# Second-attention values held in 32 bits where they are computed, and Q and K exchanged per batch of clip pairs

## The diff under test

V of a pair is computed straight in the block layout: tokens of one clip of the pair are the stationary operand, the weights of the even or the odd heads the moving one, and each result goes to its own half of the partitions; two products with a zero operand write the other blocks. V, and the transposed probabilities, are kept in 32 bits, so their low parts, the V scratch, its gathers and the clears of the three buffers go; GpSimd sets the sums' columns and the pads. The value product is one 32-bit product for each clip and two heads instead of three 16-bit ones for both clips. Q and K are computed, stored and gathered for the columns of batches of 2, 3 and 3 pairs instead of groups of two tiles; the scratch is laid out by batch, and the stack's rows stand 4 apart with a fourth row of zeros. Every engine's order and the placing of the 8 PSUM banks are new, and the counts of unread products too. The diff leaves out the orders of VectorE, ScalarE and GpSimd, TensorE's order ahead of the first attention's value products, the table of banks, and the scaling, which now takes both clips in one instruction.

```diff
+BATCH_COLS = [(PT * pairs[0], PT * (pairs[-1] + 1)) for pairs in BATCHES]
 HT = PMAX * PT
...
-        v2_room = sb("v2", [P, GROUPS * 2 * 2 * PMAX * V_RUN], F16)
+        v2_room = sb("v2", [P, NPAIR * 2 * 2 * HALF_HEADS * (HD + 1)])
...
+        def stacked(a):
+            n = BATCH_COLS[a][1] - BATCH_COLS[a][0]
+            first = (a // 2) * 2 * HEADS * HT
+            return qk3_flat[:, first:first + 2 * HEADS * n].rearrange("p (h n) -> p h n", h=2 * HEADS)
...
+            def clear_fourth_rows():
+
+                sp.wait_ge(p_tok, NTILE)
+                for first in (0, SLOT):
+                    rows = slice(first + SPREAD - 1, first + SPREAD * HD, SPREAD)
+                    to = qk3_flat[rows].bitcast(F32).rearrange("p (r c) -> p r c", c=FOURTH)
+                    sp.dma_start(to, bass.AP(zeros_in.tensor, zeros_in.offset, [[0, HD], [0, to.shape[1]], [1, FOURTH]])).then_inc(s_q3z, 16)
+
+            def in_scratch(a, part, first, pattern):
+
+                return bass.AP(scratch.tensor, scratch.offset + 2 * D * (part * TOK + BATCH_COLS[a][0]) + first, pattern)
 
             def qkw_part(g, part):
 
+                a, b = BATCH_COLS[g]
+                n = b - a
+                sp.dma_start(in_scratch(g, part, 0, [[n, P], [P * n, 3], [1, n]]), qk[:, part, :, a:b]).then_inc(s_qkw[part][g], 16)
...
             def stack(a, i, part, heads):
 
-                n = PT * len(BATCHES[a])
-                by_dim = scratch.rearrange("(d w) r n -> d w r n", d=HD)[:, heads, part, PT * BATCHES[a][0]:PT * BATCHES[a][0] + n]
-                rows = slice(SLOT * (a % 2) + i, SLOT * (a % 2) + 3 * HD, 3)
-                sp.dma_start(qk3[rows, a // 2, heads, 0:n], by_dim).then_inc(s_q3[a], 16)
+                n = BATCH_COLS[a][1] - BATCH_COLS[a][0]
+                width = n * (heads.stop - heads.start)
+                rows = slice(SLOT * (a % 2) + i, SLOT * (a % 2) + SPREAD * HD, SPREAD)
+                sp.dma_start(stacked(a)[rows, heads, :].rearrange("p h n -> p (h n)"),
+                             in_scratch(a, part, n * heads.start, [[2 * HEADS * n, HD], [1, width]])).then_inc(s_q3[a], 16)
 
             def stack_h(a):
-                for g in range(a + 1):
-                    sp.wait_ge(s_qkw[0][g], 16)
+                sp.wait_ge(s_qkw[0][a], 16)
                 stack(a, 0, 0, slice(0, 2 * HEADS))
                 stack(a, 1, 0, slice(0, HEADS))
                 stack(a, 2, 0, slice(HEADS, 2 * HEADS))
 
             def stack_l(a):
-                for g in range(a + 1):
-                    sp.wait_ge(s_qkw[1][g], 16)
+                sp.wait_ge(s_qkw[1][a], 16)
                 stack(a, 1, 1, slice(HEADS, 2 * HEADS))
                 stack(a, 2, 1, slice(0, HEADS))
-
-            def v2w(g):
-
-                sp.wait_ge(s_cvl, TPG * (g + 1))
-                whole = [t for t in range(g * TPG, (g + 1) * TPG) if TILES[t][1] == P]
-                sp.dma_start(v_scratch[P * whole[0]:P * (whole[-1] + 1), :].rearrange("(t p) e -> p t e", p=P),
-                             v2s[:, whole[0]:whole[-1] + 1].rearrange("p t s h l e -> p t (s h l e)")).then_inc(s_v2w[g], 16)
-                for t in range(whole[-1] + 1, (g + 1) * TPG):
-                    t0, n = TILES[t]
-                    sp.dma_start(v_scratch[t0:t0 + n, :], v2s[0:n, t].rearrange("p s h l e -> p (s h l e)")).then_inc(s_v2w[g], 16)
-
-            def place_v2(a):
-
-                for g in range(a + 1):
-                    sp.wait_ge(s_v2w[g], 16 * (1 + sum(n < P for _, n in TILES[TPG * g:TPG * (g + 1)])))
-                sp.wait_ge(s_pad, 16)
-                n = len(BATCHES[a])
-                for b in range(2):
-                    for odd in range(2):
-                        by_key = bass.AP(v_scratch.tensor, v_scratch.offset + (PT * BATCHES[a][0] + NT * b) * 2 * V_RUN + V_RUN * odd,
-                                         [[2 * V_RUN, V_ROWS], [PT * 2 * V_RUN, n], [1, V_RUN]])
-                        sp.dma_start(v2[SLOT * odd:SLOT * odd + V_ROWS, a, b, odd, 0:n].rearrange("p a h l e -> p a (h l e)"),
-                                     by_key).then_inc(s_v2[a], 16)
...
-            clear_v2()
-            o2_clear()
-            clear_p2T()
-            clear_pad()
+            clear_fourth_rows()
             qkw_h(0)
             qkw_l(0)
             stack_h(0)
             stack_l(0)
-            v2w(0)
             qkw_h(1)
             qkw_l(1)
-            place_v2(0)
             stack_h(1)
+            stack_l(1)
             qkw_h(2)
-            stack_l(1)
             qkw_l(2)
             stack_h(2)
-            v2w(1)
-            v2w(2)
             stack_l(2)
-            place_v2(1)
             store(0)
-            place_v2(2)
...
+                pool.wait_ge(s_wl, PARTS)
+                nc.gpsimd.memset(v2[:, :, :, :, :, HD:HD + 1], 0.0).then_inc(s_v2c, 1)
+                pool.wait_ge(s_v2c, 1)
+                nc.gpsimd.memset(v2[0:SLOT, :, :, 0, :, HD:HD + 1], 1.0).then_inc(s_v2c, 1)
+                nc.gpsimd.memset(v2[SLOT:P, :, :, 1, :, HD:HD + 1], 1.0).then_inc(s_v2c, 1)
+                pool.wait_ge(s_v2c, 3)
+
+            def none_():
+                nc.gpsimd.memset(none[:], 0.0).then_inc(s_none, 1)
+
+            def p2T_pads():
+
+                lows_done(pool, 1)
+                nc.gpsimd.memset(p2T[:, :, :, NT:SLOT], 1.0).then_inc(s_p2tz, 1)
...
-            def cvh(t):
-                n = TILES[t][1]
-                act.wait_ge(p_cv, t + 1)
-                copy(v2s[0:n, t, :, :, 0, 0:HD].rearrange("p s h e -> p (s h) e"),
-                     bank("cv", t)[0:n, 0:D].rearrange("p (h e) -> p h e", e=HD), VS / WS).then_inc(s_cvh, 1)
+            def cvh(p):
+                act.wait_ge(p_cv, p + 1)
+                if p == 0:
+                    act.wait_ge(s_v2c, 3)
+                copy(v2[:, p, :, :, :, 0:HD].rearrange("p b s j e -> p (b s j) e"),
+                     bank("cv", p)[:, 0:2 * D].rearrange("p (h e) -> p h e", e=HD), VS / WS).then_inc(s_cv, 1)
...
             def p2h(p):
                 act.wait_ge(p_p, p + 1)
-                if p == 0:
-                    act.wait_ge(s_p2tz, 16)
                 if p > 1:
                     act.wait_ge(p_pv, p - 1)
-                copy(p2T_used(p, 0), ps_p_used(p)).then_inc(s_p2h, 1)
+                copy(p2T_used(p), ps_p_used(p)).then_inc(s_p2T, 1)
...
-            def cvl(t):
-                n = TILES[t][1]
-                dve.wait_ge(s_cvh, t + 1)
-                if t == 0:
-                    dve.wait_ge(s_v2c, 2)
-                low(v2s[0:n, t, :, :, 1, 0:HD].rearrange("p s h e -> p (s h) e"),
-                    bank("cv", t)[0:n, 0:D].rearrange("p (h e) -> p h e", e=HD),
-                    v2s[0:n, t, :, :, 0, 0:HD].rearrange("p s h e -> p (s h) e"), VS / WS, s_cvl)
...
-            def p2l(p):
-                dve.wait_ge(s_p2h, p + 1)
-                nc.vector.tensor_tensor(p2T_used(p, 1), ps_p_used(p), p2T_used(p, 0), ALU.subtract).then_inc(s_p2l, 1)
...
             def qk1(g, c):
 
-                a, b = COLS[g]
+                a, b = BATCH_COLS[g]
                 if g == 0:
                     pe.wait_ge(s_wl2, LATE_LOW["qk"])
                 pe.wait_ge(s_x2l, TPG * (g + 1))
                              True, False, mov_tokens=True)
 
             def qk2(g, c):
-                a, b = COLS[g]
+                a, b = BATCH_COLS[g]
                 if g == 0:
                     pe.wait_ge(s_wl2, LATE_LOW["lora"])
                 pe.wait_ge(s_adl, g + 1)
                 split_product(bank("qk", 3 * g + c)[:, 0:b - a], [w_lora[:, part, P * c:P * (c + 1)] for part in range(2)],
                               [adT[:, part, a:b] for part in range(2)], False, True).then_inc(p_qk, 1)
 
-            def cv(t):
-                n = TILES[t][1]
-                if t == 0:
+            def cv(p):
+
+                if p == 0:
+                    pe.wait_ge(s_none, 1)
+                    pe.wait_ge(s_x2z, 2)
                     pe.wait_ge(s_wl2, LATE_LOW["v2"])
-                pe.wait_ge(s_adl, t // TPG + 1)
-                bank_free(pe, "cv", t)
-                dst = bank("cv", t)[0:n, 0:D]
-                deep_product(dst, lambda i: x2T[:, i, tile_cols(t)], lambda i: w_v2[:, i, :], True, False)
-                split_product(dst, [adT[:, part, tile_cols(t)] for part in range(2)],
-                              [w_lora[:, part, 2 * D:3 * D] for part in range(2)], False, True).then_inc(p_cv, 1)
+                pe.wait_ge(s_adl, BATCH_OF[p] + 1)
+                bank_free(pe, "cv", p)
+                blocks = bank("cv", p)[:, 0:2 * D].rearrange("p (b s e) -> p b s e", b=2, s=2)
+                for s in range(2):
+                    rows = slice(SLOT * s, SLOT * (s + 1))
+                    mm(blocks[rows, :, 1 - s, :], none[:], w_lora[:, 0, 0:D].rearrange("p (b e) -> p b e", b=2), start=True, stop=True)
+                for b in range(2):
```

(340 more changed lines are left out.)

201 lines of the change are left out of this document (74 added, 127 removed), and 26 rows, old and new, of the table RING.

## What the kernel has to compute

```python
def reference(x, ...):
    h = patches(x) @ W_tok.T + b                 # 128 clips, 46 tokens, 1440 -> 192
    n = layernorm(h)
    h = h + causal_attention(n @ Wq, n @ Wk, n @ Wv)      # one head of 192
    y = layernorm(h)
    probs = softmax(y @ W_gate.T + b_gate)       # 8 experts, the top 2 keep their weights
    lora = sum_over_top2(probs * (y @ A.T) @ B_lora.T) * 2.0
    q, k, v = split(y @ W_qkv.T + b_qkv + lora)  # 12 heads of 16
    o = softmax(q @ k.T / 4) @ v                 # within a clip, no mask
    return h + o @ W_proj.T + b_proj
```

## The kernel as it stood

| | us |
|---|---|
| median of 3 runs | 113.2 |
| lowest and highest | 111.82, 117.27 |
| the profiled execution | 111.55 |
| its span on the slowest core | 109.6 |
| TensorE busy | 93.6 (85%) |
| VectorE busy | 74.8 (68%) |
| ScalarE busy | 59.8 (55%) |
| GpSimd busy | 30.6 (28%) |

### Profiler output for the unedited kernel

One profiled execution on the slowest core, in us unless ns is written; L12 is line 12 of the kernel. 1 busy time (PEld: TensorE's weight loads), 2 busy tenths in 40 slices (PEclk: granted clock), 3 DMA queues, 4 the chain that ended last, 5 costly groups with the idle time before them and its releaser, 6 DMA issues.

```text
span 109.6 us, 2867 instructions; the slowest of 8 cores (107.1 to 109.6 us)
## 1 busy us (share of the span) xinstructions
PE 93.6 (85%) x1078; PEld 82.6 (75%) x1078; DVE 74.8 (68%) x203; ACT 59.8 (55%) x149; POOL 30.6 (28%) x77
## 2 busy tenths in 40 slices
PE   4965999899999999999989999598199509999991
PEld 4954998798989887889868989597187508998750
DVE  0055874798897968787898889895085606868931
ACT  4407830999687538795378353495135402498220
POOL 6930144074540221756185000000700000064000
PEclk9999999999999999999999999999976995569996
DMA  2989999999999446000004385269679847200121
GB/s 62 314 203 297 318 336 331 329 343 312 394 300 173 149 147 138 0 0 3 0 6 136 65 122 165 51 88 158 157 103 187 96 35 126 54 0 0 42 72 63
DMA packets 12961, 16.10 MB, mean 147 GB/s; under 512 B 4434, under 2 KB 9748, under 8 KB 12820
## 3 DMA queue, kind: packets, MB, share of 16 engines
q1 hardware_dynamic: 12948, 15.92, 56.9%
HBM read 13.62 MB, written 2.30 MB: 145 GB/s over the span
## 4 chain that ended last, share of the span: by engine, by line
PE 51%; DMA 23%; DVE 8%; SPq 8%; ACT 5%; issue 3%; POOL 1%; ACTq 0%; DVEq 0%; POOLq 0%
PE ps L1378 10%; DMA xs<-qk_scratch 7%; PE ps L1370 6%; DMA v<-w_tok_in 6%; PE ps L1371 6%; PE ps L1372 6%; DMA v_scratch<-v2s 5%; DMA qk_scratch<-qk 5%; PE ps L1611 4%; SPq L516 4%; PE ps L1580 3%; PE ps L1390 2%; PE ps L1568 2%; DVE xs L1015 2%; PE ps L1424 2%
## 5 line engine op out<-in xcount | busy, mean ns | idle before, releaser
L1370 PE MATMUL ps<-w_tok,xs 128*128 128x192 f16 (+1 forms) x66 | 16.3, 247 | 3.2 <-DVE xs L1015 2.2
L734 ACT ACTIVATE raw<-ps 46x192 f32<-46x192 f32 (+3 forms) x34 | 10.8, 356 | 12.2 <-PE ps L1604 7.4
L1372 PE MATMUL ps<-w_tok,xs 128*128 128x192 f16 (+1 forms) x66 | 16.2, 246 | 0.0
L1371 PE MATMUL ps<-w_tok,xs 128*128 128x192 f16 (+1 forms) x66 | 16.2, 246 | 0.0
L688 POOL TENSOR_TENSOR o<-raw,rc 46x192 f32<-46x192 f32 x10 | 5.1, 506 | 37.1 <-DVE rc L1201 36.6
L1015 DVE TENSOR_TENSOR xs<-raw,xs 128x512 f16<-128x512 f32 (+2 forms) x18 | 10.6, 622 | 5.8 <-ACT xs L734 5.8
L799 ACT ACTIVATE xn<-h,nb,rs 128x192 f32<-128x192 f32 (+3 forms) x24 | 10.5, 486 | 1.4 <-POOL nb L673 1.4
L1568 PE MATMUL ps<-xs 48*46 48x46 f16 (+1 forms) x192 | 4.8, 197 | 7.4 <-DMA xs<-qk_scratch 6.3
L1568 PEld LDWEIGHTS ps<-xs 48*64 48x64 f16 (+1 forms) x192 | 4.2, 114 | 8.7 <-DMA xs<-qk_scratch 6.8
L1181 DVE TENSOR_REDUCE mx<-ps 110x12 f32<-110x552 f32 x8 | 5.7, 729 | 7.1 <-PE ps L1568 7.0
L734 ACT ACTIVATE xs<-raw 128x512 f16<-128x512 f32 (+1 forms) x18 | 10.2, 605 | 0.5 <-DMA raw<-x 0.3
(11 more groups left out here) (147 smaller groups left out, 261.8 us busy)
## 6 DMA issues: line engine op xcount, KB each, us to landing
raw<-x SPq DMA_DIRECT2D x3, 768.0 KB, 13.5
v<-zeros_in SPq DMA_DIRECT2D x1, 1836.0 KB, 22.3
raw<-x SPq DMA_DIRECT2D x6, 256.0 KB, 8.3
late<-late_in SPq DMA_DIRECT2D x1, 1294.5 KB, 19.6
v<-w_tok_in SPq DMA_DIRECT2D x3, 384.0 KB, 6.9
xs<-qk_scratch SPq DMA_DIRECT2D x8, 103.5 KB, 4.5
early<-early_in SPq DMA_DIRECT2D x1, 800.0 KB, 10.1
o<-zeros_in SPq DMA_DIRECT2D x1, 768.0 KB, 27.0
```

What stands on the lines that cost most here:

```text
L734: return nc.scalar.activation(out_, in_, ACT.Copy, scale=scale)
L1370: mm(dst, stat[0], mov[0], start=start, stop=False)
L1371: mm(dst, stat[0], mov[1], start=False, stop=False)
L1372: return mm(dst, stat[1], mov[0], start=False, stop=stop)
```

## On the chip

The kernel now needs 5.8% more time.

The changed kernel takes 118.95 us (median of 4 runs) against 112.74 us before: a ratio of 1.058, 95% interval 1.042 to 1.074. It is slower by about 6%, where 108.7 us was forecast. Its profiled execution took 118.91 us, the span of its slowest core is 117.1 us (109.6 before).

What follows compares the result with a forecast made beforehand. The prediction took transfers and their issuing queue to bound the kernel where the change acts. From 113.2 us, 2 for earlier last scores and 3 behind them come off, 0.5 for slower value products goes on: 108.7 us, range 104.0 to 114.0.

Steps and rivals of the forecast that it cites:

- the second: Behind the scores of pair 5: less work and a new order save about 3 us, slower 32-bit value products give back 0.5.
- The first step: Up to the scores of pair 5: store and gather 5 us less, 3 us charged, so these scores start about 2 us earlier.
- The first attention stage: Start of the kernel, where the engines' order is new: reordered, and counted as even, with no gain or loss.
- Store and gather: Q and K transfers ahead of pair 5's scores: no queueing behind V and long contiguous gathers take 5 us off 12.3 us.
- V's products: TensorE ahead of the last Q and K products: about 1.5 us a pair, seven pairs 10.5 us against 2.6 us before.
- the sum charged 3 us: TensorE's added V work ahead of the last Q and K: 3 us beyond what the removed queueing of V gives back.
- The way to the other side: TensorE, 85% busy: 8 us more V products delay last Q and K, VectorE idles; 116 us, slower by over 2% at 0.21.

## Afterwards

### Why the prediction was wrong

The forecast was 108.7 us, a gain of 4.5 us; the kernel took 118.95 us. It was built of two steps: the last scores (those of clip pair 5) start 2 us earlier, and what follows them takes 2.5 us less.

The size of the second held. From the scores of pair 5 to the end of the span the kernel before took 109.6 - 90.35 = 19.25 us, the changed one 117.1 - 100.37 = 16.7 us, so 2.5 us less. Half of that is luck, as the kernel before ran this stretch in part at the lower clock (windows of its slowest core: us, busy us of PE, PEld, DVE, ACT, POOL, clock, DMA share, GB/s):

```profile
90.00:95.00 5.00, 4.65 (x105) 4.30 (x106) 3.48 (x5) 0.88 (x2) 0.00 (x0) 0.59 0.61 99
95.00:100.00 5.00, 5.00 (x71) 4.76 (x68) 3.25 (x7) 4.87 (x13) 2.03 (x4) 0.72 0.02 5
```

The clock is 0.59 and 0.72 in them. On the two of its cores (0 and 4) that were granted 1.00 there, the stretch took 17.9 to 18.0 us, 1.2 us more than as changed.

The first step failed by 12 us: the scores of pair 5 start 10.0 us later. It rested on three terms.

**The first attention stage was counted as even. This is the term that failed most, and the main cause of the measured outcome: with the engines' new order the first batch of Q and K leaves 9.75 us later.** The forecast put the term at nothing and gave no reason. With all the new operations run in the old order of the engines, with the old unread products and the old places in PSUM, the kernel took 108.9 and 109.5 us in two of its runs (111.6 us as the median of all four), 9.8 us (7.4 us) less than as changed. The new order takes nearly all token products first, then the whole first attention, and only then the second norm, where the old one has the second norm of the first tiles ahead of the last tiles' attention. The end of that stage moves by less than 2 us (the last transpose at 62.4 us in the mean of the cores against 60.6 us before, and with the fewer unread products of before at the start it is 60.8 us). What moves is its first result: Q and K of the first batch leave at 67.4 us instead of 57.7 us on the slowest cores, and with those fewer unread products still at 64.9 us in the mean of the cores. TensorE's list is fixed, so its scores of pair 0, which stand in it before the last Q and K products, start at 77.9 us and not at 67.9 us, and those last products end at 81.1 us instead of 71.5 us.

In means of the eight cores, the loss can be laid out in three stretches, bounded by the first store of Q and K and by the scores of pair 2, which wait for their gathered stack in both kernels (us):

| | before | changed | new operations, old order |
|---|---|---|---|
| first store leaves | 57.6 | 66.5 | 58.0 |
| from it to the scores of pair 2 | 21.8 | 20.5 | 22.9 |
| from these to the end | 29.1 | 27.1 | 25.3 |

The late first store, 8.9 us, is more than the whole loss. Of what the old order gives back, 8.5 us lie ahead of the first store, the middle takes 2.4 us more, and 1.8 us come behind.

**Store and gather were to take 5 us less. The stores got slower and used up most of it.** The new scratch has rows of 368 and 552 bytes. A store of 207 KB took 7.3 us where one of 192 KB took 3.0 us before. With rows padded to 384 and 576 bytes and nothing else changed the kernel took 113.2 us, 5.7 us less; padded to 400 and 560 bytes it took 118.6 us. The new batches and their layout alone, put into the kernel before, raised it from 112.3 to 116.7 us. The gain of the long gathers was real but small, 3.6 us against 4.5 us. From the first store to the scores of pair 2 the slowest cores of the two kernels need the same, 79.19 - 57.67 = 21.5 us before and 89.06 - 67.42 = 21.6 us after, although the queue no longer carries any V; in the mean of the cores it is 21.8 us and 20.5 us. With the padded rows it is 17.0 us in the mean, so about the 5 us of the forecast were there to be had, and the rows' length took most of them. The kernel before already had a sign of it: its two big stores of V, 204 KB in rows of 816 bytes, took 6.0 to 6.9 us on the eight cores, and those of Q and K, 192 KB in rows of 512 bytes, 2.7 to 3.3 us.

The Trainium skill, in "DMA: Bandwidth & Descriptors", section Specifications, gives 512 bytes as the least transfer for the full rate, with a read-modify-write below. By that rule the batches of 552 bytes should have been quick, and the padded one of 384 bytes slow. The runs show the reverse. Rows of 552 bytes took 7.3 us for 207 KB. In the old order rows of 384 bytes took 2.1 us for 144 KB, and rows of 368 bytes 4.3 us for 138 KB:

```profile
qk_scratch<-qk SPq DMA_DIRECT2D x2, 138.0 KB, 4.3
```

In the new order the same padding brought less there, 3.4 to 4.0 us on the eight cores against 4.2 to 4.8 us. The measurement decides: here 512 bytes is no border, and whether the rows are whole numbers of 64 (or of 32) bytes matters.

**V's products were to take 1.5 us a pair.** They took 0.83 us (two pairs in 1.65 us), so seven pairs are 5.8 us and not 10.5 us. The price of 0.42 ns a column was read from products of 46 columns (24 in 0.48 us), each of which needs about as long, 20 ns, as one of 96 columns (ten in 0.21 us). The two halves of V's heads go to different halves of the output partitions, with 64 stationary columns each. The Trainium skill, in "TensorEngine Tiling (Array Packing)", section Key Properties, says that different tiles work in parallel, and the trace agrees, since products of 184 columns, with 128 stationary ones, follow each other every 0.08 us in it, and 96 columns at that pace would need about 40 ns (an estimate). This error pointed the other way, and 5.8 us against the 2.6 us of four tiles before is 3.2 us more, where the sum charged 3 us: here a charge that was not worked out from the 10.5 us met the measured one by luck.

Order and store are not simply added. In the new order a quick store saves 5.7 us, in the old order 1.1 to 1.7 us (107.8 against 108.9 and 109.5), because there the long store runs beside other work. Waits also cost clock. In the changed kernel TensorE was idle for 3.78 us before 89.06 us, and then ran half as fast, as these windows of its slowest core show, in the same columns:

```profile
85.00:90.00 5.00, 1.22 (x42) 0.99 (x41) 0.08 (x2) 0.58 (x1) 0.51 (x1) 0.86 0.82 128
90.00:95.00 5.00, 5.00 (x60) 4.50 (x56) 2.59 (x4) 2.12 (x6) 0.00 (x0) 0.50 0.33 59
```

A clock of 0.50 is the lower level, 1.2 GHz. With the old order the same stretch is granted 1.00:

```profile
85.00:90.00 5.00, 4.20 (x60) 3.15 (x59) 2.00 (x4) 2.37 (x4) 0.00 (x0) 1.00 0.44 113
90.00:95.00 5.00, 4.52 (x132) 4.19 (x133) 3.77 (x8) 3.57 (x7) 1.02 (x2) 1.00 0.02 5
```

So the clock carries part of the order's 9.8 us. One core of the changed kernel (core 1) was granted 1.00 from 80 us on and needed 25.9 us from the scores of pair 2 to the end, where the slowest core needed 28.0 us; by these two, the lower clock cost the slowest core about 2 us, an estimate. It cost something ahead as well: between 10 and 15 us every core of the changed kernel was granted 0.50 to 0.66, also with fewer unread products (0.50 to 0.68), against 1.00 before and 0.86 to 1.00 in the old order. The way to the other side that the forecast thought strongest was 116 us, by V's products and by a reordered first stage that leaves VectorE idle. It had the right direction; V was not its cause, and the first stage was, through its late first batch.

With the new operations, the old order and rows padded to 384 and 576 bytes the kernel took 107.8 us, 0.963 of the kernel before (0.958 to 0.968). So what the change removes is worth in total what the forecast said, though not where it said: on the slowest cores the scores of pair 5 start 2.8 us earlier (87.52 us, forecast 2 us), and what follows takes 18.4 us, 0.9 us less (forecast 2.5 us). What came with it, the order and the rows' length, cost more.

What stays open: the orders of the first stage and of the tail, the places in PSUM and the unread products were put back together, so their shares are known only from the stretches above. Whether the border is 64 or 32 bytes, and whether it counts in DRAM or in SBUF, was not tested. Whole rows alone do not make every store quick: the last stores of Q and K in the kernel before, 168 KB in rows of 448 bytes, took 4.1 to 5.5 us, with gathers in flight beside them.

### What to carry to other kernels

Judge a reordering by when the first batch reaches its transfer, not by when the stage ends: with in-order engines a late first batch pushes back everything that is listed behind its use. When a scratch is laid out anew, try rows of whole multiples of 64 bytes even if padding moves more data: 207 KB in rows of 552 bytes took 7.3 us, 216 KB in rows of 576 bytes 2.8 to 4.5 us (slowest cores). And count what the kernel at hand already shows: its store of V in rows of 816 bytes took twice as long as that of Q and K in rows of 512. Long runs on the reading side do not pay for odd rows on the writing side.

### What the hardware showed that was not expected

In the changed kernel, stores with rows of 552 and 560 bytes took 4.8 to 7.3 us on the eight cores, those with rows of 576 bytes 2.7 to 4.5 us, at nearly the same size; those with rows of 368 and 400 bytes took 4.2 to 5.6 us, those with 384 bytes 3.4 to 4.0 us. Products of 96 columns with 64 stationary columns, alternating between the halves of the output partitions, follow each other every 21 ns, as fast as those of 46 columns (19 ns).
